# A two-layer recurrent and attention model with experts in one kernel: the order of the last pipeline ticks, of the choice of experts, and of layer 1's routing

## The chip, the cores and the metric

The kernel runs on one core of one Trainium2 chip. The metric is the device time of one execution in microseconds (us), and what is told is the median of several runs. Engines are TensorE (PE; its weight loads are PEld), VectorE (DVE), ScalarE (ACT), GpSimd (POOL) and SyncE (SP, which here issues the plain transfers).

## The reference, cut to what matters

The input holds 16 sequences of 256 tokens of 128 values, 4,096 tokens in all. Two layers follow each other. In each, an attention branch and an expert branch start from the same normalized rows and are joined.

```python
xn = layernorm(x)
s  = gated_linear_attention(xn)          # 4 heads, key width 128, value width 32, chunks of 64 tokens
g  = silu(experts_of_8(xn))              # top 2 of 8: (a * sigmoid(b)) @ Wo + bo, a|b = xn @ W1[e] + b1[e]
x  = x + s * g
xn = layernorm(x)
s  = causal_attention(xn)                # 16 heads of width 8
g  = silu(rmsnorm(experts_of_16(xn)))    # top 2 of 16: (tanh(xn @ mag[e]) * cos(softplus(xn @ freq[e]) + 0.1 + phase[e])) @ down[e]
x  = x + s * g
```

The weights of the two experts of a token come from a softmax over the router's logits.

## The kernel before

**Units.** The 4,096 tokens are 32 tiles of 128 rows, 16 blocks of 256 (one per sequence) and 8 row groups of 512. The experts work on rows sorted by expert: GpSimd scatters the normalized rows into a table in memory (`xs`), each group of 512 sorted rows is read back and put through one expert per tile of 128, and GpSimd scatters the results to `ys`, from where they are fetched in token order. Layer 0 has 18 such groups, layer 1 has 20 (there is room for tiles that are not full).

**Order.** Nothing plans the order. A function `walk` is run once for each engine with that engine's own set of steps, and each engine executes its steps in exactly this order. Between engines stand semaphores (`Sig`: `at(unit, step)` is the count to wait for). TensorE's results go into a ring of four banks of the accumulation memory, eight from `mha_begin` on: a matmul waits until the bank it takes next has been read.

**Ticks.** The gated linear attention runs as ticks: tick t computes the gates' logits of block t, the queries, keys and values of block t-1, the scores of block t-2, the outputs of block t-3, and the projection of block t-4. A tick has three parts, 0 to 2. Ticks 0 to 7 run beside the scatter of rows, ticks 8 to 19 beside the expert groups of layer 0; `TICKS` says which tick goes with which group, 0 being none. In an expert group g, `turn(0, g+1)` turns the next group's rows (TensorE L605; ScalarE's copy of the high half L1089, VectorE's of the low half L1605), `ffn0(g, 0)` and `ffn0(g, 1)` are two halves of expert matmuls (L650 to L652, each result as three products of high and low halves), with tanh on ScalarE (L1100) and the product on VectorE, and `ffn0(g, 2)` multiplies the group before down (L664) and adds its bias (VectorE L1624). In GpSimd's `experts0` the stores of a group's results (L1912) follow two groups later, behind a wait on the tick or on the expert matmuls, and `output_gates` multiplies the gated outputs of a tick's oldest block. Matmuls of a tick's scores stand at L519 and L524.

**Choice.** VectorE takes the logits as they come, one row group after another, and chooses in `choose(l, h)`: a maximum (L1393), a mask of the maximum (L1395), a tie-break (L1397, L1399), a strided write of the one-hot choice (L1401), and the same again for the second expert. It does so in two halves of 16 tiles, the first behind row group 4 in layer 0 and 3 in layer 1, the second behind row group 7:

```python
if h == (4, 3)[l] or h == 7:
    choose(l, h // 4 if h < 4 else h // 7)
```

TensorE's `route` counts the choices (L454), VectorE's `route` turns counts into slots (L1444, L1445), and `route_end` has three parts on VectorE: `experts_of_tiles` (which expert each sorted tile belongs to, L1456 to L1461; in layer 1 also the phases, L1463, behind a small matmul at L462), `weights_started` and `weights_ended` (L1467 to L1488).

**Layer 1 before its experts.** `join` fetches `ys`, adds it and normalizes (VectorE's first clearing L1726 stands here). The causal attention runs in rounds `mha(n, n+1)`, five to a block: three of scores (TensorE L768 to L775 and the row maxima's matmuls L748, VectorE's row maxima L1753, ScalarE's exponentials L1227) and two with the outputs. Rounds 0 to 19 run beside join and norm. Then come `route(1)` and its three ends; then 18 scatters with rounds 20 to 37, and, after every two or three of them, a step `mf(t)` that splits a piece of the layer's expert weights (512 KB; ScalarE L957, VectorE L1497) into two halves, and whose end lets SP load a further piece. The values' matmuls of the normalized rows stand at L719.

```python
do["route"](1)
for part in range(3):
    do["route_end"](1, part)
for t in range(7):
    for e in range(18 * t // 7, 18 * (t + 1) // 7):
        do["scatter"](1, e, 18)
        mha(20 + e, 21 + e)
    do["mf"](t)
```

Of the kernel before, what the change touches and what calls it, by code (L numbers as in the profile page):

```python
# [10 lines left out]
ALU = mybir.AluOpType  # L11
# [10 lines left out]
TICKS = (8, 9, 0, 10, 11, 0, 12, 13, 0, 14, 15, 0, 16, 0, 17, 0, 18, 19, 0)  # L22
# [46 lines left out]
def build(nc, A, out):  # L69
    with ExitStack() as ctx:  # L70
# [229 lines left out]
        def walk(do):  # L300
# [34 lines left out]
            for g in range(19):  # L335
                t = TICKS[g]
                if g + 1 < 18:
                    do["turn"](0, g + 1)
                if t:
                    do["gla"](t, 0)  # L340
                do["ffn0"](g, 0)
                do["ffn0"](g, 1)
                if t:
                    do["gla"](t, 1)
                do["ffn0"](g, 2)
                if t:
                    do["gla"](t, 2)
            do["mha_begin"]()
# [9 lines left out]
            for part in range(3):  # L358
                do["route_end"](1, part)
            for t in range(7):  # L360
                for e in range(18 * t // 7, 18 * (t + 1) // 7):
                    do["scatter"](1, e, 18)
                    mha(20 + e, 21 + e)
                do["mf"](t)
# [22 lines left out]
        def _(eng):  # L387
# [58 lines left out]
            def route(l):  # L446
                N, O = 64 * EXPERTS[l], one_hot[:, 0:64 * EXPERTS[l]]
                nh = N // 2
                eng.wait_ge(*chosen[l].at(1))
                eng.wait_ge(*set_dve.at(0, 4))  # L450
                for n, lhs in enumerate((trib, onesb)):
                    for i in range(2):
                        b = bank(("count", l, n, i), counts.at(l, 2 * n + i))
                        mm(b[:, 0:nh], lhs, O[:, nh * i:nh * i + nh]).then_inc(counted.sem, 1)  # L454

            def route_end(l, part):
                if l == 1 and part == 0:
                    b = bank(("table", l), routed[l].at(0, 22))
                    eng.wait_ge(*routed[l].at(0, 21))
                    eng.wait_ge(*ld["phase"].at(0))  # L460
                    for c in range(2):
                        i = mm(b[:, 80 * c:80 * c + 80], phe[0:16, 128 * c:128 * c + 128], RS[l]["oh"][0:16, :])  # L462
                    i.then_inc(tabled.sem, 1)
# [91 lines left out]
            def gla(t, part):  # L555
# [21 lines left out]
                else:  # L577
# [106 lines left out]
            def ffn0(g, part):  # L684
                if part < 2 and g < 18:
                    expert_up(0, g, 2 * part)
                    expert_up(0, g, 2 * part + 1)
                if g >= 1 and part == (1 if g == 17 else 2):
                    down0(g - 1)
# [175 lines left out]
        def _(eng):  # L865
# [58 lines left out]
            def spread(h):  # L924

                table(EXP_LN)
                eng.wait_ge(*chosen[0].at(h, 5))
                act(cexp[:, 128 * h:128 * h + 128], cexp[:, 128 * h:128 * h + 128], ACT.Exp).then_inc(chosen_exp.sem, 1)

            def route(l):  # L930
# [3 lines left out]
                eng.wait_ge(*chosen[l].at(1))  # L934
# [105 lines left out]
            def gla(t, part):  # L1040
# [28 lines left out]
                else:  # L1069
# [6 lines left out]
                    if at(t) and beside:  # L1076
                        gate_logs(t)
                    if at(t - 4):
                        attended(t - 4)

# [201 lines left out]
        def _(eng):  # L1282
# [75 lines left out]
            def logits_taken(l, g):  # L1358
                h, E = due(l, CHOOSE, g), EXPERTS[l]
                if h is not None:  # L1360
# [13 lines left out]
                    if h == (4, 3)[l] or h == 7:  # L1374
                        choose(l, h // 4 if h < 4 else h // 7)

            def choose(l, h):

                E, C, Z = EXPERTS[l], chosen[l], 16 * EXPERTS[l]
                sh = [128, 16, E]  # L1380
                L3 = RS[l]["cu"][:, Z * h:Z * h + Z].rearrange("p (t e) -> p t e", e=E)
                cand = RS[l]["to"][:, 0:Z].rearrange("p (t e) -> p t e", e=E)
                ix = RS[l]["ix"][:, 0:16]
                Oem = one_hot[:, 0:64 * E].rearrange("p (e k t) -> p e k t", e=E, k=2)
                tsh = slice(16 * h, 16 * h + 16)
                rv = bc(rev[l], 1, sh)
                eng.wait_ge(*l_moved.at(8 * l + 4 * h + 3))
# [3 lines left out]
                for k in range(2):  # L1391
# [11 lines left out]
                    if k == 0:  # L1403
                        if l == 0:
                            ce = cexp[:, Z * h:Z * h + Z].rearrange("p (t e) -> p t e", e=E)
                            tt(ce, L3, bc(mk, 2, sh), ALU.subtract).then_inc(C.sem, 1)
                            s += 1
# [42 lines left out]
            def experts_of_tiles(l):  # L1450
# [9 lines left out]
                if l == 1:  # L1460
                    step(ts(R["oh"], ef, part, None, ALU.is_equal), 21)  # L1461
                    eng.wait_ge(*tabled.at(0))
                    step(ts(pht, bank_of["table", l][:, 0:160], 0.1 + 1.5707963267948966, INV2PI, ALU.add, ALU.mult), 22)  # L1463

            def weights_started(l):
                E, z, k, step = EXPERTS[l], total, (21, 23)[l], step_of(routed[l])
                step(tt(RS[l]["q"], best[1], best[0], ALU.subtract), k)  # L1467
# [96 lines left out]
            def gated(b):  # L1564
                eng.wait_ge(*o_gate.at(b))
# [4 lines left out]
            def gla(t, part):  # L1570
# [26 lines left out]
                else:  # L1597
# [29 lines left out]
            def ffn0(g, part):  # L1627
                if part < 2 and g < 18:
                    hidden0(g, part)
                if part == 2 and g >= 1:  # L1630
                    biased0(g - 1)
# [171 lines left out]
        def _(eng):  # L1803
# [44 lines left out]
            def route(l):  # L1848
# [9 lines left out]
                eng.wait_ge(*chosen[l].at(1))  # L1858
# [56 lines left out]
            def experts0(g, part):  # L1915
                if part == 0 and g >= 2:
                    t = TICKS[g]
                    eng.wait_ge(*(att.at(t - 2, 0) if 0 < t < 18 else up[0].at(g, 1) if g < 18 else down[0].at(17)))
# [14 lines left out]
            def gla(t, part):  # L1933
                if part == (0 if t >= OUTPUTS_EARLY else 1) and 0 <= t - 4 < NB:
# [210 lines left out]
```

## Time and profile before

| what | value |
|---|---|
| median of 3 runs | 977.48 us (976.5 to 978.25) |
| the profiled execution's own time | 976.08 us |
| its span in the trace | 974.2 us |
| mean granted TensorE clock | 0.869 of full speed |
| busy: PE | 721.3 us, 74% of the span |
| busy: DVE | 653.4 us, 67% |
| busy: ACT | 610.7 us, 63% |
| busy: POOL | 447.7 us, 46% |

The profile is of one execution; its own time is 1.4 us below the median of the runs shown. Shares are means over the whole span. A time such as 226.68 is the start of an instruction in us from the span's start. Stages, as the trace shows them: layer 0's norm and choice to 37, route and its scatter to 156, layer 0's groups from there to 361, join and layer 1's norm with rounds 0 to 19 until 492, the choice until 499.5, route and its ends until 519.9, the scatter with rounds 20 to 37 until 621, layer 1's experts from there to 917, and the last join.

### The profile page before, as it was taken

To read this page: it belongs to the slowest core of one execution; us is meant where nothing else is said; L and a number is where in the kernel's file an instruction comes from. 1 tells how busy PE (TensorE), PEld (TensorE's weight loads), DVE (VectorE), ACT (ScalarE), POOL (GpSimd) and SP (SyncE) were. 2 spreads that over 40 slices of the span, in tenths; PEclk is the share of its full clock that TensorE was granted. 3 is DMA by queue.
4 is the path that set the end of the run, shared out by engine and by line. 5 is a ranking of instruction groups with operands and counts; after the bars stand their busy time and mean duration, and the time that the engine had idled before them with its cause. 6 is when DMAs were issued, how large, how long until landed. Compare 5 with 4: busy or idle time off the path is not lost.

```text
span 974.2 us, 20676 instructions
## 1 busy us (share of the span) xinstructions
PE 721.3 (74%) x7862; PEld 559.0 (57%) x7862; DVE 653.4 (67%) x1206; ACT 610.7 (63%) x1137; POOL 447.7 (46%) x468
## 2 busy tenths in 40 slices
PE   6747778798888970686927676787888888888670
PEld 5535557788788860454614444565666666666540
DVE  5767776676776536766676544576687688678547
ACT  5653646856866543674613434676878788788765
POOL 5475773233343472100006656223666666666632
PEclk8777998999999995777965778798999999999865
DMA  9811222021111217000005222200111111111073
GB/s 300 323 46 44 74 61 59 20 58 46 28 49 44 58 44 206 1 1 1 2 1 189 71 80 85 56 18 22 41 34 40 41 33 42 39 32 31 18 190 89
DMA packets 62355, 63.77 MB, mean 65 GB/s; under 512 B 7378, under 2 KB 52322, under 8 KB 62132
## 3 DMA queue, kind: packets, MB, share of 16 engines
q1 hardware_dynamic: 53300, 44.02, 15.6%
q0 software_dynamic: 8960, 18.43, 5.8%
q8 instruction: 65, 1.06, 0.5%
q14 instruction: 30, 0.25, 0.1%
HBM read 31.88 MB, written 30.55 MB: 64 GB/s over the span
## 4 chain that ended last, share of the span: by engine, by line
PE 24%; DVE 15%; ACT 13%; issue 9%; another core or an unknown queue 2%; POOL 2%; DMA 1%; SPq 0%; ACTq 0%; DVEq 0%; POOLq 0%
ACT arena L1227 4%; PE bank L710 4%; PE bank L775 3%; PE bank L787 3%; PE bank L680 2%; DVE arena L1753 2%; DVE arena L1660 2%; DVE arena L1640 2%; ACT L870 2%; DVE arena L1658 2%; PE bank L789 1%; ACT arena L1128 1%; PE bank L768 1%; PE bank L748 1%
## 5 line engine op out<-in xcount | busy, mean ns | idle before, releaser
L1912 POOL DMA_INDIRECT ys<-arena x152 | 164.0, 1079 | 214.2 <-DVE arena L1624 78.5
L1893 POOL DMA_INDIRECT xs<-arena x128 | 133.8, 1045 | 82.6 <-issue 31.4
L1227 ACT ACTIVATE arena<-bank 128x512 f32<-128x512 f32 x192 | 98.9, 599 | 82.3 <-PE bank L775 58.8
L1753 DVE TENSOR_REDUCE arena<-bank 128x2 bf16<-128x512 f32 (+1 forms) x192 | 119.4, 683 | 41.2 <-PE bank L748 37.0
L650 PE MATMUL bank<-arena 128*128 128x128 bf16 x608 | 106.6, 221 | 19.6 <-DVE arena L1605 13.3
L651 PE MATMUL bank<-arena 128*128 128x128 bf16 x608 | 106.6, 221 | 0.0
L652 PE MATMUL bank<-arena 128*128 128x128 bf16 x608 | 106.6, 220 | 0.0
L1741 DVE SCALAR_TENSOR_TENSOR arena<-arena,bank 128x512 bf16<-128x512 bf16 x64 | 46.1, 746 | 71.1 <-ACT arena L1200 61.5
L870 ACT ACT_TABLE_LOAD x70 | 89.8, 1283 | 1.2
L650 PEld LDWEIGHTS bank<-arena 128*128 x608 | 59.4, 98 | 23.9 <-issue 13.2
L710 PE MATMUL bank<-arena 128*128 128x256 f32 x256 | 68.3, 415 | 0.9 <-issue 0.9
L651 PEld LDWEIGHTS bank<-arena 128*128 x608 | 60.0, 99 | 0.2
L652 PEld LDWEIGHTS bank<-arena 128*128 x608 | 59.9, 98 | 0.0
L710 PEld LDWEIGHTS bank<-arena 128*128 128x128 f32 x256 | 51.5, 212 | 9.6 <-issue 2.6
L1844 POOL TENSOR_TENSOR arena<-arena 128x4 f32<-128x4 f32 x16 | 16.2, 1011 | 88.8 <-DVE arena L1330 81.3
L1949 POOL TENSOR_TENSOR arena<-arena 128x1024 f32<-128x1024 f32 x19 | 44.8, 2357 | 20.4 <-ACT arena L1137 18.3
L680 PE MATMUL bank<-arena 128*128 x320 | 41.8, 286 | 13.6 <-POOL arena L1949 11.7
L745 PE MATMUL bank<-arena 32*128 32x256 bf16 (+1 forms) x512 | 22.9, 273 | 38.4 <-DVE arena L1741 15.0
L499 PE MATMUL bank<-arena 128*128 128x256 bf16 x128 | 38.1, 298 | 16.5 <-issue 8.7
L680 PEld LDWEIGHTS bank<-arena 128*128 128x128 f32 x320 | 39.6, 200 | 16.7 <-issue 16.1
L1200 ACT ACTIVATE arena<-bank 128x512 bf16<-128x512 f32 x64 | 36.6, 606 | 18.6 <-PE bank L710 17.4
L1944 POOL TENSOR_TENSOR arena<-arena 128x512 f32<-128x512 f32 x40 | 40.6, 1035 | 10.6 <-DVE arena L1660 10.6
(232 smaller groups left out, 1981.0 us busy)
## 6 DMA issues: line engine op xcount, KB each, us to landing
xs<-arena SPq DMA_DIRECT2D x19, 516.0 KB, 7.5
arena<-xs SPq DMA_DIRECT2D x38, 258.0 KB
arena<-ys SPq DMA_DIRECT2D x32, 256.0 KB, 5.1
arena<-in_MF SPq DMA_DIRECT2D x8, 512.0 KB
ys<-arena POOLq DMA_INDIRECT x152
arena<-in_x SPq DMA_DIRECT2D x8, 256.0 KB, 6.3
arena<-in_W SPq DMA_DIRECT2D x8, 256.0 KB, 2.8
xs<-arena POOLq DMA_INDIRECT x128
```

Of the source, the lines that this page charges most:

```text
L650: mm(o, hi, b[:, 0, c4], stop=False)
L651: mm(o, hi, b[:, 1, c4], start=False, stop=False)
L652: i = mm(o, lo, b[:, 0, c4], start=False)
L680: i = mm(k[:, 128 * j:128 * j + 128], tb[g % 2][:, h0:h0 + 128], D, start=(c == 0), stop=(c == 1))
L710: j = mm(k[:, 256 * z:256 * z + 256], Wqk[:, c:c + 128], xnT[:, 256 * b:256 * b + 256])
L870: eng.preload_act_table_set(name)
L1227: act(PT[kt_][:, i, gs[0]:gs[0] + len(gs), :], bank_of["s2", b, n, i][:, :].rearrange("p (g q) -> p g q", q=w), ACT.Exp, scale=8 ** -0.5). ...
L1741: stt(T, hiT[n % 2], low_of[n // 2], bank_of["qk1", b, n][:, :], ALU.mult, ALU.add).then_inc(m_qk_moved.sem, 1)
L1753: red(negM[b % 2][:, u, 32 * i + gs[0]:32 * i + gs[0] + len(gs)], kv_, op=ALU.max, negate=True).then_inc(m_max.sem, 1)
L1893: eng.indirect_dma_start(xs[l][:, :], bass.IndirectOffsetOnAxis(ap=slot_i[l][:, m:m + 1], axis=0), xrow[:, t, :], None).then_inc(rows_move ...
L1912: eng.indirect_dma_start(ys[l][:, :], bass.IndirectOffsetOnAxis(ap=yid[g % 4][:, j:j + 1], axis=0), y[:, 128 * j:128 * j + 128], None).the ...
L1949: tt(T, T, U, ALU.mult).then_inc(f1_h.sem, 1)
```

## The change

It has four parts. (1) `choose` works on three pieces of tiles, 0 to 15, 16 to 27 and 28 to 31, behind row groups 4, 6 and 7 in layer 0 and 3, 6 and 7 in layer 1; counts and sums of exponentials wait for the pieces that they need. (2) Ticks 8 to 16 go with every second expert group of layer 0, and ticks 17 to 19 stand behind the last group. A tick beside the groups gets a fourth part, at the head of the next group: on ScalarE `attended` and `gate_logs` move there from part 2. Group 16's down matmuls and bias come ahead of the expert matmuls' place in step 17, the gating of blocks 13 to 15 goes from GpSimd to VectorE, and the last step's stores don't wait for a tick. (3) In layer 1 the experts of tiles are placed behind rounds 20 and 21, the weights behind rounds 22 to 24; the phases' matmul and its use go with the weights. (4) The pieces of `mf` move: none behind the first two stretches of rounds, two at once in the fourth and sixth.

```diff
-TICKS = (8, 9, 0, 10, 11, 0, 12, 13, 0, 14, 15, 0, 16, 0, 17, 0, 18, 19, 0)
+GATED_LATE = 13
+CHOICES = ((4, 6, 7), (3, 6, 7))
+TICKS = (8, 0, 9, 0, 10, 0, 11, 0, 12, 0, 13, 0, 14, 0, 15, 0, 16, 0, 0)
...
                     do["turn"](0, g + 1)
+                if g and TICKS[g - 1]:
+                    do["gla"](TICKS[g - 1], 3)
                 if t:
                     do["gla"](t, 0)
...
                 if t:
                     do["gla"](t, 2)
+            for t in (17, 18, 19):
+                for part in range(4):
+                    do["gla"](t, part)
             do["mha_begin"]()
...
             do["route"](1)
-            for part in range(3):
-                do["route_end"](1, part)
             for t in range(7):
                 for e in range(18 * t // 7, 18 * (t + 1) // 7):
                     do["scatter"](1, e, 18)
                     mha(20 + e, 21 + e)
-                do["mf"](t)
+                for part in ((0,), (1, 2), (), (), (), (), ())[t]:
+                    do["route_end"](1, part)
+                for c in ((), (), (0,), (1, 2), (3,), (4, 5), (6,))[t]:
+                    do["mf"](c)
             do["mf"](7)
...
-                eng.wait_ge(*chosen[l].at(1))
+                eng.wait_ge(*chosen[l].at(2))
...
-                if l == 1 and part == 0:
+                if l == 1 and part == 1:
                     b = bank(("table", l), routed[l].at(0, 22))
...
-                if g >= 1 and part == (1 if g == 17 else 2):
+                if g >= 1 and part == (0 if g == 17 else 2):
                     down0(g - 1)
...
-                eng.wait_ge(*chosen[0].at(h, 5))
+                eng.wait_ge(*chosen[0].at(2 * h, 5))
...
                     if at(t - 3) and beside:
                         outputs_scale(t - 3)
-                    if at(t) and beside:
-                        gate_logs(t)
+                    if at(t - 4) and not beside:
+                        attended(t - 4)
+                elif beside:
                     if at(t - 4):
                         attended(t - 4)
+                    if at(t):
+                        gate_logs(t)
...
-                    if h == (4, 3)[l] or h == 7:
-                        choose(l, h // 4 if h < 4 else h // 7)
+                    if h in CHOICES[l]:
+                        choose(l, CHOICES[l].index(h))
...
+                t0, t1 = ((0, 16), (16, 28), (28, 32))[h]
+                n, zs = t1 - t0, slice(E * t0, E * t1)
+                sh = [128, n, E]
...
             def gated(b):
+                if b >= GATED_LATE:
+                    eng.wait_ge(*o_rs.at(b))
+                    tt(ors[b % 2], ors[b % 2], s_all[:, 2 * b:2 * b + 2, :].rearrange("p t d -> p (t d)"), ALU.mult).then_inc(o_gate.sem, 1)
...
-                    eng.wait_ge(*(att.at(t - 2, 0) if 0 < t < 18 else up[0].at(g, 1) if g < 18 else down[0].at(17)))
+                    if g < 18:
+                        eng.wait_ge(*(att.at(t - 2, 0) if t else up[0].at(g, 1)))
                     store(0, g - 2, 1)
...
-                if part == (0 if t >= OUTPUTS_EARLY else 1) and 0 <= t - 4 < NB:
+                if part == (0 if t >= OUTPUTS_EARLY else 1) and 0 <= t - 4 < GATED_LATE:
                     output_gates(t - 4)
```

## Rows read from the trace of the kernel before

**Rows 1.** Chain that ended last, 499 to 525: start, us, what.

```profile
501.44 15.38 issue
```

**Rows 2.** VectorE in order of time: start, us, line, tiles, [idle before].

```profile
32.44 0.29 DVE L1393 TENSOR_REDUCE arena<-arena 128x16 f32<-128x128 f32 x1
...
36.33 0.73 DVE L1401 TENSOR_TENSOR arena<-arena 128x128 bf16<-128x128 f32 x1
...
518.40 0.19 DVE L1467 TENSOR_TENSOR arena<-arena 128x32 f32<-128x32 f32 x1
```

**Rows 3.** VectorE in order of time, layer 1's last logits and choice.

```profile
481.11 2.48 DVE L1753 TENSOR_REDUCE arena<-bank 128x2 bf16<-128x512 f32 x4 [0.81 <-PE bank L748]
...
492.59 0.42 DVE L1393 TENSOR_REDUCE arena<-arena 128x16 f32<-128x256 f32 x1
...
498.20 1.30 DVE L1401 TENSOR_TENSOR arena<-arena 128x256 bf16<-128x256 f32 x1
```

**Rows 4.** TensorE in order of time, the values of a row group.

```profile
482.91 0.61 PE L719 MATMUL bank<-arena 128*128 128x128 f32 x4
```

**Rows 5.** ScalarE in order of time, an expert group without a tick.

```profile
229.69 0.59 ACT L1089 ACTIVATE arena<-bank 128x512 bf16<-128x512 f32 x1
230.30 1.28 ACT L870 ACT_TABLE_LOAD   x1
231.59 0.60 ACT L1100 ACTIVATE arena<-bank 128x512 f32<-128x512 f32 x1
```

**Rows 6.** TensorE in order of time, layer 0's groups, with and without a tick.

```profile
173.77 0.65 PE L605 MATMUL bank<-arena 128*128 128x128 f32 x4
...
226.68 0.66 PE L605 MATMUL bank<-arena 128*128 128x128 f32 x4
...
231.15 0.22 PE L650 MATMUL bank<-arena 128*128 128x128 bf16 x1 [1.73 <-DVE arena L1605]
...
232.49 2.00 PE L664 MATMUL bank<-arena 128*128 128x128 f32 x16
...
234.33 0.60 PE L605 MATMUL bank<-arena 128*128 128x128 f32 x4
...
248.94 0.66 PE L605 MATMUL bank<-arena 128*128 128x128 f32 x4
```

**Rows 7.** TensorE in order of time, the later groups of layer 0.

```profile
309.63 0.60 PE L605 MATMUL bank<-arena 128*128 128x128 f32 x4
...
330.53 1.95 PE L519 MATMUL bank<-arena 128*128 128x128 f32 x16
...
358.61 2.02 PE L664 MATMUL bank<-arena 128*128 128x128 f32 x16
```

**Rows 8.** VectorE in order of time, a late bias instruction and the first clearing.

```profile
320.64 0.67 DVE L1624 TENSOR_TENSOR arena<-bank,arena 128x512 f32<-128x512 f32 x1
...
370.79 0.30 DVE L1726 MEMSET arena<- 128x128 uint32 x2 [9.43 <-DMA ys<-arena]
```

**Rows 9.** Chain that ended last, 366 to 375: layer 0's last store.

```profile
368.41 2.24 DMA ys<-arena
```

**Rows 10.** VectorE in order of time, from layer 1's route to its rounds.

```profile
512.51 0.82 DVE L1456 TENSOR_TENSOR arena<-arena 128x640 f32<-128x640 f32 x1
...
516.46 0.26 DVE L1461 TENSOR_SCALAR arena<-arena 128x80 f32<-128x80 f32 x1
...
519.91 2.48 DVE L1753 TENSOR_REDUCE arena<-bank 128x4 bf16<-128x512 f32 x4
...
532.29 2.48 DVE L1753 TENSOR_REDUCE arena<-bank 128x2 bf16<-128x512 f32 x4
...
543.80 1.22 DVE L1497 TENSOR_TENSOR arena<-arena 128x1024 bf16<-128x1024 f32 x1
```

**Rows 11.** GpSimd in order of time, the last write of layer 1's scatter.

```profile
611.45 0.96 POOL L1893 DMA_INDIRECT xs<-arena  x1 [0.30 <-issue]
```

**Rows 12.** ScalarE in order of time, one of three such waits.

```profile
549.92 2.07 ACT L1227 ACTIVATE arena<-bank 128x512 f32<-128x512 f32 x4 [6.85 <-remote]
```

More of the change, by code:

```diff
@@ L576, in gla @@
                         values(t - 1)
-                else:
+                elif part == 2:
                     if at(t - 3) and not beside:
@@ L933, in route @@
                     eng.wait_ge(*varied1.at(NG - 1))
-                eng.wait_ge(*chosen[l].at(1))
+                eng.wait_ge(*chosen[l].at(2))
                 for n, dst in enumerate(("cu", "to")):
@@ L1068, in gla @@
                         decays(t - 1)
-                else:
+                elif part == 2:
                     if at(t - 3) and not beside:
@@ L1373, in logits_taken @@
                            ALU.add).then_inc(l_moved.sem, 1)
-                    if h == (4, 3)[l] or h == 7:
-                        choose(l, h // 4 if h < 4 else h // 7)
+                    if h in CHOICES[l]:
+                        choose(l, CHOICES[l].index(h))
             def choose(l, h):
[L1379 to L1383, printed above, removed]
+                E, C = EXPERTS[l], chosen[l]
+                t0, t1 = ((0, 16), (16, 28), (28, 32))[h]
+                n, zs = t1 - t0, slice(E * t0, E * t1)
+                sh = [128, n, E]
+                L3 = RS[l]["cu"][:, zs].rearrange("p (t e) -> p t e", e=E)
+                cand = RS[l]["to"][:, 0:n * E].rearrange("p (t e) -> p t e", e=E)
+                ix = RS[l]["ix"][:, 0:n]
                 Oem = one_hot[:, 0:64 * E].rearrange("p (e k t) -> p e k t", e=E, k=2)
-                tsh = slice(16 * h, 16 * h + 16)
+                tsh = slice(t0, t1)
                 rv = bc(rev[l], 1, sh)
-                eng.wait_ge(*l_moved.at(8 * l + 4 * h + 3))
+                eng.wait_ge(*l_moved.at(8 * l + t1 // 4 - 1))
                 if h:
@@ L1404, in choose @@
                         if l == 0:
-                            ce = cexp[:, Z * h:Z * h + Z].rearrange("p (t e) -> p t e", e=E)
+                            ce = cexp[:, zs].rearrange("p (t e) -> p t e", e=E)
                             tt(ce, L3, bc(mk, 2, sh), ALU.subtract).then_inc(C.sem, 1)
@@ L1461, in experts_of_tiles, with weights_started @@
                     step(ts(R["oh"], ef, part, None, ALU.is_equal), 21)
+            def weights_started(l):
+                E, z, k, step = EXPERTS[l], total, (21, 23)[l], step_of(routed[l])
+                if l == 1:
                     eng.wait_ge(*tabled.at(0))
                     step(ts(pht, bank_of["table", l][:, 0:160], 0.1 + 1.5707963267948966, INV2PI, ALU.add, ALU.mult), 22)
-            def weights_started(l):
-                E, z, k, step = EXPERTS[l], total, (21, 23)[l], step_of(routed[l])
                 step(tt(RS[l]["q"], best[1], best[0], ALU.subtract), k)
@@ L1596, in gla @@
                         gate_sigmoids(t)
-                else:
+                elif part == 2:
                     if at(t - 1):
@@ L1629, in ffn0 @@
                     hidden0(g, part)
-                if part == 2 and g >= 1:
+                if g >= 1 and part == (0 if g == 17 else 2):
                     biased0(g - 1)
@@ L1857, in route @@
                         eng.memset(b, 0.0).then_inc(set_pool.sem, 1)
-                eng.wait_ge(*chosen[l].at(1))
+                eng.wait_ge(*chosen[l].at(2))
                 eng.memset(RS[l]["onesc"], 1.0).then_inc(routed_ones.sem, 1)
```

## Prediction

> **What bounds the kernel now.** I read the busy time by stage first: no engine is full anywhere, so the time is a sum of stages, each with its own chain, and a part of the change is worth what it takes off the chain of its own stage. Then I read the chain that ended last. It shows one hole of its own in layer 1: 15.38 us of "issue" [rows 1], in which TensorE has counted the choices and stands until VectorE has placed the tiles' experts. Last I read each engine in order of time around every edit, to see who waits for whom.
>
> **Layer 0's choice in three pieces.** VectorE is behind here, not the logits: the second choice begins at 32.44, right behind the first, with three copies of logits already due, and runs to 37.06 without a gap, 4.62 us for 12 instructions over 128 elements a partition [rows 2]. The counts, the remaining silus and the first gates stand behind it. The change makes two pieces of it, 96 and 32 elements. An instruction over 128 elements takes 0.29, one over 32 takes 0.19 [rows 2]; with the gap of 0.04 that is 0.22 to 0.33 each, and the strided pick (0.73 at 128, 1.30 at 256 [rows 2, 3]) goes at 4.45 ns an element. So 96 elements cost 3.95 and 32 cost 2.8: 6.75 in place of 4.62, +2.1 us. Bounds: 0 if cost went with the elements alone, +4.6 if a small instruction cost as much as a large one. The row at 32 elements lies nearer the fixed cost, so I take **+2.1**. The small last piece saves nothing, since the middle one isn't off the path.
>
> **Layer 1's choice in three pieces.** The last choice runs from 492.59 to 499.50, 6.91 us over 256 elements, right behind the last logits [rows 3]. With 64 elements it takes 8 times 0.24, two picks of 0.44 and a masking of 0.3: 3.2 us. But 192 elements (5.7 us by the same rates) now stand behind the logits of row group 6, in front of the row maxima that begin at 481.11 [rows 3]. Those slip to 486.0. The values' matmul that needs the first maxima's bank ran at 482.91 [rows 4]; it now waits for 486.7, 3.8 us, and everything down to the last logits is one chain behind it. 3.8 lost, 3.7 won: **+0.1**, from -3.7 (the slip is hidden) to +2.5 (all 5.7 on the path).
>
> **Ticks one to two groups, three behind the last group.** Group by group, an empty group (no tick) behind a tick takes TensorE from 226.68 to 234.33, and the tick group behind it to 248.94: 22.26 for one tick in two groups [rows 6]. Before, three groups held two ticks. In the empty group TensorE stands 1.73 for the second half of its expert matmuls, because ScalarE reaches the next group's rows only at 229.69, behind the gates' exponentials and the copy [rows 5, 6]. The new fourth part puts these behind the rows, so that wait goes. What is late next: the down matmul at 232.49 needs the bank of the first tanh, which starts at 231.59 behind a table load [rows 5, 6]; ScalarE's work ahead of it is the same in another order. So an empty group wins only 0.15, not 1.73, and two groups take 22.1. The first group that differs is group 1, with its next rows turned at 173.77 [rows 6]; from there seven pairs of 22.1 and one empty group of 7.5: group 16 begins at 336.0. Its bias instruction ends 11.68 later, as in the old group 12, which also held tick 16 behind an empty group (309.63 to 321.31 [rows 7, 8]): 347.7, some 6 us ahead of the old group 16, which stood one tick and an empty group behind that.
>
> These are given back. Counted from group 16's rows: projection of block 12 ends at +14.6, expert matmuls 1.5 to +16.7, two downs of 2.0 [rows 7] with half a group, tanh and product between them to +23.4, scores 3.0 (16 matmuls in 1.95 [rows 7] and 8 more) to +26.3, then square, mean, table load, log and exp for block 14, the same for block 15, its gates, projection and copy, some 16 short instructions of 0.4 to 0.7 in a row: +34.5. That is 370.5. The last stores of POOL (ten of 1.26 [rows 11], then 2.24 to land [rows 9]) land at 366.9, earlier. The fetch waits for both, and layer 1's first clearing on VectorE with it; that was at 370.79 [rows 8], when the stores had landed at 370.65 [rows 9]. So what set the fetch changes from POOL's stores to ticks 17 to 19, and the time hardly: **-0.2**. The gating that goes from POOL to VectorE for blocks 13 to 15 is one of the short instructions in this sum for the last two; nothing covers it there. Bounds: -6 if each pair also won half of what is left of the 1.73 (0.8, seven times), +4 if the tail's matmuls run at the lower of TensorE's two clocks.
>
> A switch of tables is weighed here. The tail has one on its path: the load lasts 1.28 and the next instruction starts 1.29 after it began [rows 5]. The Trainium skill (ScalarE: Activation LUTs, What ACT_TABLE_LOAD costs) puts a drain of about 1.38 us beside the load. By the row the tail ends at 370.5, by the page at an estimated 371.9; the trace shows no such gap, so the row decides.
>
> **Layer 1's experts of tiles and weights behind rounds of scores.** From 512.51 to 516.72 VectorE places tiles' experts, until 519.91 it makes the weights, waiting for TensorE and ScalarE in it [rows 10]. Now round 20's maxima start at 512.5 in place of 519.91, on matmuls that TensorE did from 501.5 in the hole [rows 1]: 512.5 to 515.0. Round 21's matmuls need the last bank of these, so its maxima come at 516.0 to 518.5; then the experts of tiles, 4.2, to 522.8; round 22's maxima end at 525.3, where they ended at 534.77 [rows 10]: 9.5 ahead. TensorE does not stand for this, its round 22 is ready by 521. Behind round 24 come the weights, 2.1 without the waits, in place of a 1.22 step of MF weights [rows 10]: 8.6 ahead. The two MF steps that left the early rounds come later as second ones behind rounds 29 and 34, 1.22 each on the same chain: **-6.2** at the first expert matmul. The scatter follows: POOL starts it at the same time, its 64 writes need 81 us at 1.26 each, and it ended at 612.41 [rows 11] after standing for rounds, so it has some 17 us to give. SP issues the weights' loads 16 us later, behind round 24; round 26 needs the first some 9 us after. Bounds: -11 to +4, from what these loads do (below).
>
> **Sum.** +2.1 + 0.1 - 0.2 - 6.2 = -4.2 us. The profiled execution took 976.08 (span 974.2), so 971.9; the median of the runs is 1.40 higher, 977.48, which gives **973.3**. The moved pool wait of group 18 and the removed one cost nothing: POOL has stores queued there anyway.
>
> **Rivals.** (a) *The standing with a load goes.* Three times, in the first round behind an odd MF step, ScalarE stands 6.85 for something that the trace puts down to none of its engines [rows 12]; I suspect the loads of MF weights that such a step sets off. Behind round 24 no MF step remains, and the loads move to other rounds: one or two of the three vanish, -4.6 more: 968.7. Against it: rounds 30 and 35 get two loads each. (b) *Nothing to speak of.* VectorE's waits in the rounds come back: if of the 8.6 only 3 are left, because the MF steps in pairs and the late loads each hold a round, the sum is -1: 976.5. For it: if VectorE's wait is for scores and not for itself, work taken from it moves only the waits. (c) *Slower: the late loads stop the rounds.* 3 MB (two MF pieces and the down weights) now come in the middle of rounds 25 to 27, where before they met rounds 20 to 22 with VectorE behind. If each MF piece stops ScalarE as those three did [rows 12], one costs 6.85 and makes the sum +2.7, two 13.7 and +9.5; in the middle +6.1, 983.6. It decides from 4.2 us on. Against it: rounds 20 to 22 show no such stand under the same 3 MB. (d) *The early end doesn't come:* that the choices' last small pieces shorten nothing is in my sum already; if both did as meant (-1.8 and -3.7) the time is 965.
>
> **Chances.** Forecast 0.45 (its own range 969.5 to 976.5), (a) 0.18, (b) 0.19, (c) 0.13, (d) 0.05. 0.2% (2 us) is about what a measurement of this kernel can tell from no change, so "faster" is below 975.5: nearly all of the forecast with (a) and (d), 0.64; the same 0.20; slower, (c) and a little of (b), 0.16. The range leaves out (d) and the upper half of (c): 966.5 to 980.5.
>
> **What the new profile would show.** Layer 0's scan behind the counts two us later; tick groups only at every second group, with no wait of expert matmuls for the rows' low part; the fetch released by ScalarE's last copy, not by a store; the last choice of layer 1 ending within 1.5 of where the stages before put it; rounds 20 to 24 some 9 us earlier against the counts, the hole of 15.38 cut to about 11.5 but for its first round filled; the first expert matmul of layer 1 about 6 earlier. I am wrong if the middle choices hide, if the pairs of groups differ from 22.1 by more than half a us (eight times that counts), or if the MF loads stop the rounds where they come now.

## The result and the profile after

| | median, us | range | runs |
|---|---|---|---|
| kernel before | 976.5 | 971.7 to 978.72 | 10 |
| changed kernel | 984.38 | 979.86 to 990.21 | 10 |

The ratio is 1.0084 (95% interval 1.0058 to 1.0109): the change makes the kernel 8.2 us slower (5.7 to 10.6). I had forecast 4.2 us faster, and the time lies above my range.

Line numbers have moved: TensorE's turn of rows L605 is L613, the maxima's matmuls L748 are L756, the last scores L775 are L783; ScalarE's exponentials L1227 are L1238; VectorE's maxima L1753 are L1770; GpSimd's scatter L1893 is L1910 and its stores L1912 are L1929.

**Layer 0's choice**, VectorE in order of time (start, us, line, tiles), the middle piece's first and the last piece's first and last instruction:

```profile
32.26 0.25 DVE L1406 TENSOR_REDUCE arena<-arena 128x12 f32<-128x96 f32 x1
...
36.34 0.19 DVE L1406 TENSOR_REDUCE arena<-arena 128x4 f32<-128x32 f32 x1
...
38.75 0.30 DVE L1414 TENSOR_TENSOR arena<-arena 128x32 bf16<-128x32 f32 x1
```

The two pieces, with one copy of logits now between them, run from 32.26 to 39.05, where one piece ran from 32.44 to 37.06 [rows 2]: 6.8 in place of 4.6.

**Layer 1's choice**, VectorE in order of time: logits of row group 6, the middle piece, row maxima, logits of row group 7, the last piece.

```profile
487.67 0.22 DVE L1383 TENSOR_TENSOR arena<-bank,arena 128x64 f32<-128x64 f32 x1 [0.46 <-PE bank L419]
487.93 0.35 DVE L1406 TENSOR_REDUCE arena<-arena 128x12 f32<-128x192 f32 x1
...
492.63 1.01 DVE L1414 TENSOR_TENSOR arena<-arena 128x192 bf16<-128x192 f32 x1
493.27 2.42 DVE L1770 TENSOR_REDUCE arena<-bank 128x2 bf16<-128x512 f32 x4
...
505.31 0.21 DVE L1383 TENSOR_TENSOR arena<-bank,arena 128x64 f32<-128x64 f32 x1
...
508.39 0.44 DVE L1414 TENSOR_TENSOR arena<-arena 128x64 bf16<-128x64 f32 x1
```

From the logits of group 6 to those of group 7 it takes 17.64. Before, they stood at 480.08 and 492.34, 12.26 apart, and they are 12.3 apart in every other profile with the old choice of layer 1. So the middle piece costs 5.4 of its 5.7; the last piece gives back 3.6 (508.83 less 505.31, against 499.50 less 492.34).

TensorE in order of time shows where the 5.4 come from: the values' matmul and the eight matmuls behind it, in the changed kernel, then those eight in the kernel before.

```profile
493.95 0.71 PE L727 MATMUL bank<-arena 128*128 128x128 f32 x4 [3.28 <-DVE arena L1770]
494.55 3.68 PE L718 MATMUL bank<-arena 128*128 128x256 f32 x8
```

```profile
483.36 1.89 PE L710 MATMUL bank<-arena 128*128 128x256 f32 x8
```

The values' matmul starts 6.28 behind the logits of group 6, where it started 2.83 behind them [rows 4]: it slips by 3.45. In this slip TensorE stands 3.28, and then its clock falls: the granted clock is 0.59 of full speed from 494.00 to 498.20, mostly the lower of its two levels, where it was 1.00 before. The eight matmuls take 3.68 in place of 1.89, another 1.8.

**The ticks behind the last group**, the chain that ended last (start, us, what) from the scores of the last blocks to the fetch:

```profile
362.80 2.02 PE bank L672 x16
364.82 1.79 PE bank L527 x16
366.61 0.91 PE bank L532 x8
367.56 2.54 another core or an unknown queue
370.13 0.40 ACT arena L1032
...
377.50 0.39 ACT arena L1046
377.91 0.36 SPq L2073
```

ScalarE's last copy, no longer a store, releases the fetch, as forecast; but at 377.91, where it was 370.79 [rows 8]. Of these 7.1 us, 4.4 stand already at layer 0's first expert matmul (table below). In the middle of the chain stand 2.54 us that the profile gives to none of its engines.

**Layer 1's scatter**, ScalarE in order of time, the exponentials of rounds 21 and 22; then TensorE's last scores of round 22 and the matmuls that it started behind them; then the first and the last write of GpSimd's first run, and the write behind it:

```profile
529.05 2.07 ACT L1238 ACTIVATE arena<-bank 128x512 f32<-128x512 f32 x4 [5.35 <-PE bank L783]
...
542.07 2.06 ACT L1238 ACTIVATE arena<-bank 128x512 f32<-128x512 f32 x4 [10.46 <-remote]
```

```profile
535.51 2.17 PE L783 MATMUL bank<-arena 128*128 128x512 bf16 x4 [0.36 <-issue]
...
539.24 3.70 PE L718 MATMUL bank<-arena 128*128 128x256 f32 x8
```

```profile
522.10 1.06 POOL L1910 DMA_INDIRECT xs<-arena  x1 [12.07 <-DVE arena L1458]
...
539.23 0.96 POOL L1910 DMA_INDIRECT xs<-arena  x1 [0.30 <-issue]
542.42 0.95 POOL L1910 DMA_INDIRECT xs<-arena  x1 [2.23 <-remote]
```

Here is the main reading. ScalarE's exponentials of round 22 wait in the code for nothing but the four matmuls of L783. By their rows these end at 537.68. ScalarE starts at 542.07, and the profile writes "remote", as it finds no instruction that ends then. TensorE's results were late by 4.4 us, and they came 1.9 us after GpSimd's run of 14 writes had ended at 540.19. The trace's record of semaphore updates has the four that these matmuls send at 542.05 to 542.15, so ScalarE was not the late one; and TensorE had meanwhile started other matmuls, as its row at 539.24 shows. Whether the results or only their signals were late, the trace doesn't tell. The Trainium skill (Perfetto Trace Analysis, Tensor Engine Instruction) says that the end of a TensorE row is computed from the instruction's size and not observed; this agrees with rows that end at 537.68 and a consumer that gets its data at 542.07.

On the chain that ended last, the pieces that the profile gives to none of its engines add up to 20.6 us between the choice and layer 1's first expert matmul before the change, and to 22.4 in the changed kernel. The order has moved these waits and not taken them away.

The stages, each the distance between the starts or ends of the rows named, for the kernel before, for its program a second time, for the parts alone and for the changed kernel:

| from ... to | before | again | ticks | order | choices | changed |
|---|---|---|---|---|---|---|
| start to end of layer 0's choice | 37.1 | 36.6 | 37.2 | 36.7 | 39.6 | 39.1 |
| to layer 0's first expert matmul | 126.4 | 128.4 | 128.1 | 128.0 | 128.5 | 128.9 |
| to layer 1's first clearing (the fetch) | 207.3 | 209.7 | 215.0 | 208.6 | 208.8 | 210.2 |
| to the end of layer 1's choice | 128.7 | 125.9 | 125.8 | 125.9 | 131.5 | 130.8 |
| to the first write of the scatter | 13.3 | 13.3 | 13.3 | 13.3 | 13.3 | 13.3 |
| to layer 1's first expert matmul | 108.9 | 109.0 | 112.1 | 110.0 | 113.2 | 107.9 |
| to the end | 352.6 | 352.5 | 353.7 | 353.0 | 354.0 | 352.5 |

An untouched stage differs by 2 to 4 us between profiles: 126.4 to 128.5 in the second row, 108.9 to 113.2 in the sixth for the old order, and in the fourth 125.8 to 129.1 in the eight profiles of this study that have layer 1's old choice there. So single differences of that size prove nothing; the timed runs below decide.

### The profile page after: what moved, and what is told of

It reads as the page before. It is cut to its first block, busy times and chain, and to the rows that moved or that the text cites. A ratio compares the mean times of both kernels' runs of the same rounds, so it can differ in the third digit from the quotient of the medians.

```text
span 982.5 us, 20698 instructions
## 1 busy us (share of the span) xinstructions
PE 732.5 (75%) x7862; PEld 564.6 (57%) x7862; DVE 654.9 (67%) x1232; ACT 606.7 (62%) x1134; POOL 444.4 (45%) x465
## 4 chain that ended last, share of the span: by engine, by line
PE 20%; DVE 19%; ACT 13%; issue 8%; another core or an unknown queue 3%; DMA 1%; POOL 0%; SPq 0%; ACTq 0%; DVEq 0%
PE bank L718 4%; ACT arena L1238 4%; DVE arena L1770 3%; PE bank L795 3%; PE bank L688 2%; PE bank L783 2%; ACT L878 2%; DVE arena L1677 2%; DVE arena L1657 2%; DVE arena L1675 1%; DVE arena L1758 1%; PE bank L797 1%; ACT arena L1139 1%; ACT arena L1211 1%
## 5 line engine op out<-in xcount | busy, mean ns | idle before, releaser
L1929 POOL DMA_INDIRECT ys<-arena x152 | 163.5, 1076 | 228.7 <-DVE arena L1641 87.4
L1910 POOL DMA_INDIRECT xs<-arena x128 | 134.3, 1049 | 81.1 <-issue 32.1
L1238 ACT ACTIVATE arena<-bank 128x512 f32<-128x512 f32 x192 | 99.2, 601 | 88.7 <-PE bank L783 52.9
L1770 DVE TENSOR_REDUCE arena<-bank 128x2 bf16<-128x512 f32 (+1 forms) x192 | 119.2, 682 | 37.6 <-PE bank L756 31.9
L658 PE MATMUL bank<-arena 128*128 128x128 bf16 x608 | 108.1, 222 | 11.1 <-DVE arena L1576 5.2
L659 PE MATMUL bank<-arena 128*128 128x128 bf16 x608 | 108.1, 222 | 0.0
L660 PE MATMUL bank<-arena 128*128 128x128 bf16 x608 | 108.1, 222 | 0.0
L718 PE MATMUL bank<-arena 128*128 128x256 f32 x256 | 72.1, 432 | 0.9 <-issue 0.9
L718 PEld LDWEIGHTS bank<-arena 128*128 128x128 f32 x256 | 53.2, 219 | 11.7 <-issue 4.1
L1631 DVE SCALAR_TENSOR_TENSOR arena<-arena,bank 128x512 f32<-128x512 f32 x36 | 24.1, 686 | 40.6 <-issue 20.6
L688 PEld LDWEIGHTS bank<-arena 128*128 128x128 f32 x320 | 41.1, 207 | 17.0 <-issue 16.4
L1211 ACT ACTIVATE arena<-bank 128x512 bf16<-128x512 f32 x64 | 36.6, 607 | 20.1 <-PE bank L718 16.8
```

What stands on the lines that cost most here:

```text
L658: mm(o, hi, b[:, 0, c4], stop=False)
L659: mm(o, hi, b[:, 1, c4], start=False, stop=False)
L660: i = mm(o, lo, b[:, 0, c4], start=False)
L688: i = mm(k[:, 128 * j:128 * j + 128], tb[g % 2][:, h0:h0 + 128], D, start=(c == 0), stop=(c == 1))
L718: j = mm(k[:, 256 * z:256 * z + 256], Wqk[:, c:c + 128], xnT[:, 256 * b:256 * b + 256])
L1211: act(hiT[n % 2], bank_of["qk1", b, n][:, :], ACT.Copy).then_inc(m_qk_hi.sem, 1)
```

## The experiments

**Ticks alone.** Kernel before with the new `TICKS`, the fourth part, the ticks behind the last group and what goes with them; choices and layer 1 as before.

```diff
-TICKS = (8, 9, 0, 10, 11, 0, 12, 13, 0, 14, 15, 0, 16, 0, 17, 0, 18, 19, 0)
+TICKS = (8, 0, 9, 0, 10, 0, 11, 0, 12, 0, 13, 0, 14, 0, 15, 0, 16, 0, 0)
```

> The kernel before with the ticks alone (every second group, a fourth part, three ticks behind the last group). Theory A (GpSimd's back-to-back indirect writes hold TensorE's results, so the ticks behind the last group run slowly beside the last stores): 2 to 4 us slower than before, with the fetch of layer 1 released by ScalarE's last copy and some 3 us later than before against the start of the groups. Theory B (that loss in the profile was a chance of the clock): within 1 us of before, as predicted (-0.2).

Ratio 1.0029 (1.0004 to 1.0054), 2.9 us slower (0.4 to 5.3): theory A, though the low end of the interval lies within the 1 us of theory B. In the profile the fetch comes 7.7 later than before against the first expert matmul, more than the 3 that theory A gave. The chain that ended last shows the place:

```profile
359.73 11.11 another core or an unknown queue
370.84 0.02 issue
370.86 0.02 ACT arena L1020
```

the matmuls whose results ScalarE takes there:

```profile
364.82 1.06 PE L532 MATMUL bank<-arena 128*128 128x128 f32 x8
```

and GpSimd beside it, the first and the last of eight stores in one run:

```profile
359.33 0.96 POOL L1929 DMA_INDIRECT ys<-arena  x1 [1.21 <-DVE arena L1641]
...
368.35 0.96 POOL L1929 DMA_INDIRECT ys<-arena  x1 [0.30 <-issue]
```

ScalarE stands 10.6 us for TensorE while the eight stores run, and goes on 1.5 us after they end. About half of this stand is TensorE's own work (5.6 in the changed kernel in the same place); the rows of L532 end at 365.88 and ScalarE starts at 370.86, so the results are 5.0 late.

**Layer 1's order alone.**

```diff
-            for part in range(3):
-                do["route_end"](1, part)
...
-                do["mf"](t)
+                for part in ((0,), (1, 2), (), (), (), (), ())[t]:
+                    do["route_end"](1, part)
+                for c in ((), (), (0,), (1, 2), (3,), (4, 5), (6,))[t]:
+                    do["mf"](c)
```

> The kernel before with layer 1's order alone (experts of tiles and weights behind rounds of scores, weight pieces moved). Theory A (in this stage GpSimd's 64 writes set the pace, as TensorE's results come late while they run back to back): 0 to 2 us faster, and the first expert matmul of layer 1 comes no more than 2 us earlier against the counts. Theory B (the prediction: VectorE's place in the order sets it): 5 to 7 us faster.

Ratio 0.9982 (0.9956 to 1.0007), 1.8 us faster, between 4.3 faster and 0.7 slower. The 6.2 that I forecast are outside. In its profile the scatter begins with a run of 14 writes too, and ScalarE stands 10.56 in round 22, as in the changed kernel.

**Choices alone.**

```diff
-                    if h == (4, 3)[l] or h == 7:
+                    if h in CHOICES[l]:
```

> The kernel before with the choices in three pieces alone. The prediction: layer 0 +2.1, layer 1 +0.1, so 2.2 us slower. The rival, from the trace after (all of the middle choice lies on the chain): layer 0 +2.1, layer 1 +1.7, so 3.8 us slower.

Ratio 1.0051 (1.0028 to 1.0074), 5.0 us slower. The 2.2 of the prediction are just outside; of the two expectations the trace's is nearer. Layer 0's choice ends 2.7 us later than the mean of the four profiles with the old one (36.9), so some 2.3 are left for layer 1's. The three parts add up to +6.1; the whole gave +8.2 (5.7 to 10.6).

**Scatter written behind the rounds.** This was meant to take GpSimd's writes out of the rounds, and did not.

```diff
                 for e in range(18 * t // 7, 18 * (t + 1) // 7):
-                    do["scatter"](1, e, 18)
                     mha(20 + e, 21 + e)
                 do["mf"](t)
+            for e in range(18):
+                do["scatter"](1, e, 18)
```

> The kernel before with layer 1's 18 stretches of scatter put behind rounds 20 to 37 instead of between them, so that no write of GpSimd runs beside a round. The whole gets longer by the writes' 81 us less what the rounds win. Theory A (the writes hold TensorE): the 18 rounds take at most 4.7 us each (before: 97.5 us from the first maxima to the last exponentials, 5.4 each), and no result of TensorE comes more than 1 us after the end of its record. Theory B (the rounds have this pace by themselves, the late results are the rounds' own): 5.2 to 5.5 us each, with the same late results.

977.04 us, in a single execution, as are the times below that stand without a ratio. GpSimd has no other step in this stage, so moving the scatter in `walk` changes no engine's program; its pace comes from its own waits on the rounds. It is the kernel before a second time (column "again"). The three stands of ScalarE, 6.85, 6.88 and 6.81 in the first profile [rows 12 has one], are there again with 6.91, 6.92 and 6.92, so they are no chance.

**Scatter held until round 37 is done**, by GpSimd's own wait:

```diff
+                if l == 1 and i == 0:
+                    eng.wait_ge(*fifth_multiplied(37))
-                if i >= 2:
-                    eng.wait_ge(*(part_multiplied(i - 2) if l == 0 else fifth_multiplied(20 + i - 2)))
+                if i >= 2 and l == 0:
+                    eng.wait_ge(*part_multiplied(i - 2))
```

> The kernel before, where GpSimd starts layer 1's scatter only when TensorE has done round 37, so that no write runs beside rounds 20 to 37. The whole gets longer by some 70 us. Theory A (GpSimd's back-to-back writes hold TensorE's results): the 18 rounds go at 4.7 us each or less (before: 97.5 us from the first maxima to the last exponentials, 5.4 each), the three stands of ScalarE of 6.8 us are gone, and no result of a round's matmuls comes more than 1.5 us behind its record. Theory B (the rounds have this pace, and the stands come from the loads of the weight pieces): 5.2 us each or more, and the three stands stay.

1,037.33 us. VectorE's first maxima, then ScalarE's exponentials of rounds 25 and 37:

```profile
521.12 2.48 DVE L1762 TENSOR_REDUCE arena<-bank 128x4 bf16<-128x512 f32 x4
```

```profile
542.80 1.57 ACT L1230 ACTIVATE arena<-bank 128x512 f32<-128x512 f32 x3 [2.16 <-PE bank L778]
...
593.12 2.06 ACT L1230 ACTIVATE arena<-bank 128x512 f32<-128x512 f32 x4 [1.13 <-PE bank L778]
```

Eighteen rounds take 74.1 us (595.18 less 521.12), 4.1 each, against 5.4 before with the same loads of weight pieces beside them. Where ScalarE stood 6.85 in round 25 [rows 12] it stands 2.16, and the releaser is TensorE by name. On the chain no piece of these rounds is left without an engine, against 20.6 us before. Theory A holds; the loads, which I had suspected, don't cause the stands. Not all of the 23 us are the stands: TensorE, which stood less, was also granted a higher clock in these rounds, 0.90 of full speed against 0.75, and was busy 61.4 us in place of 73.7. How much of that is on the chain was not measured.

**Scatter free**, GpSimd's 64 writes in one run:

```diff
-                if i >= 2:
-                    eng.wait_ge(*(part_multiplied(i - 2) if l == 0 else fifth_multiplied(20 + i - 2)))
+                if i >= 2 and l == 0:
+                    eng.wait_ge(*part_multiplied(i - 2))
```

> The kernel before, where GpSimd's writes of layer 1's scatter wait for no round: 64 writes in one run of some 81 us. Theory A: TensorE's results come late during the whole run, the rounds beside it go at 6 us each or more, and the stage up to the first expert matmul of layer 1 is not shorter than before (109 us), rather 3 to 8 us longer. Theory B (GpSimd's writes and the rounds don't touch each other, GpSimd only waits for rounds): the rounds keep 5.4 us, the scatter ends 17 us earlier and the first expert matmul comes 2 to 5 us earlier.

1,028.77 us, ratio 1.0548 (1.0519 to 1.0578): 53 us slower, in the direction of theory A and far beyond its size. GpSimd's first and last write, TensorE's last scores of round 21 and its first matmuls after a long stand, and ScalarE before and in round 21:

```profile
513.60 1.50 POOL L1902 DMA_INDIRECT xs<-arena  x1 [12.06 <-DVE arena L1450]
...
594.89 0.96 POOL L1902 DMA_INDIRECT xs<-arena  x1 [0.30 <-issue]
```

```profile
531.93 1.03 PE L778 MATMUL bank<-arena 128*128 128x256 bf16 x4
...
597.00 0.62 PE L748 MATMUL bank<-arena 32*128 32x256 bf16 x8 [53.38 <-issue]
```

```profile
530.42 0.38 ACT L1245 ACTIVATE arena<-bank 128x256 f32<-128x256 f32 x1 [1.04 <-remote]
596.26 0.60 ACT L1230 ACTIVATE arena<-bank 128x512 f32<-128x512 f32 x1 [65.45 <-remote]
```

The matmuls' rows end at 532.96. ScalarE gets their results at 596.26, 0.4 us after GpSimd's last write ended at 595.85, and 63.3 after the rows. TensorE itself issued nothing for 53 us, up to 597.00, but this follows from the late results: its next matmuls wait in the code for banks, among them one that ScalarE's exponentials have to read, and they start 0.14 us after the first of these exponentials ends at 596.86.

**Plain writes beside the rounds.** The held kernel, with 64 plain writes of GpSimd, 128 rows of 512 bytes each, beside the rounds; the indirect ones stay behind round 37. The plain ones are extra transfers that the result doesn't need.

```diff
                 if l == 1 and i == 0:
+                    eng.wait_ge(*routed[l].at(0, 14))
+                    for m in range(64):
+                        eng.wait_ge(rows_moved[m % 16].sem, 64 + 16 * (m // 16))
+                        eng.dma_start(ys[1][128 * m:128 * m + 128, :], xrow[:, m % 32, 0:128]).then_inc(rows_moved[m % 16].sem, 16)
                     eng.wait_ge(*fifth_multiplied(37))
```

> The kernel with the scatter behind round 37, and beside rounds 20 to 37 a run of 64 plain writes of GpSimd (128 rows of 512 bytes into a table that is written again later; an extra transfer that the result doesn't need). Theory A1 (any back-to-back transfers issued by GpSimd hold TensorE): ScalarE stands tens of us in one piece beside that run, as with the 64 indirect writes in one run (65), and the kernel takes 1,070 us or more. Theory A2 (only indirect ones, with their offsets read from on-chip memory): the rounds keep 4.1 to 4.4 us and the kernel takes 1,034 to 1,042 us.

1,038.8 us. GpSimd's first 32 plain writes (the last ends at 548.19), and ScalarE's exponentials of rounds 25 and 37:

```profile
512.45 17.09 POOL L1885 DMA_DIRECT2D ys<-arena  x32 [12.26 <-DVE arena L1450]
```

```profile
540.79 1.57 ACT L1230 ACTIVATE arena<-bank 128x512 f32<-128x512 f32 x3 [2.16 <-PE bank L778]
...
590.22 2.06 ACT L1230 ACTIVATE arena<-bank 128x512 f32<-128x512 f32 x4 [1.93 <-PE bank L778]
```

Theory A2: the exponentials of round 25 start 41.6 us behind the end of the choice, 42.0 in the held kernel, with the same stand of 2.16, and here too no piece of the chain in these rounds is without an engine. Not transfers as such and not GpSimd's issuing, but the indirect writes delay TensorE's results.

**The tail without stores.** The changed kernel, its last six stores of layer 0 behind the last copy:

```diff
+                if part == 0 and g == 18:
+                    eng.wait_ge(*s0_done.at(NB - 1))
```

> The changed kernel, where GpSimd's last six stores of layer 0 wait for the last tick's copy on ScalarE, so that they don't run beside ticks 17 to 19. The fetch then comes later by the stores behind the ticks, some 8 us. Theory A: from the last turned rows to that copy 34 to 36 us (37.8 with the stores beside it in the changed kernel). Theory B (the tail is long by itself): 37 to 39 us.

986.79 us. TensorE's last turned rows and ScalarE's last copy:

```profile
339.46 0.60 PE L613 MATMUL bank<-arena 128*128 128x128 f32 x4
```

```profile
374.43 0.38 ACT L1046 ACTIVATE arena<-bank 128x256 f32<-128x256 f32 x1 [1.52 <-PE bank L560]
```

35.35 us from the one to the end of the other, within theory A; 37.8 in the changed kernel and 42.1 in the kernel with the ticks alone, whose eight stores ran as one. My working had 34.5. Of the 2.5 between this kernel and the changed one, 1.8 are a late result: in the changed kernel the rows of L547 end at 368.29 and ScalarE starts at 370.13, here it starts 0.07 behind them. The other 0.7 lie behind it, where TensorE's granted clock is 0.73 of full speed in the changed kernel (372 to 378) and 1.00 here (370 to 375).

**One piece.** Layer 1's new order, and each choice in one piece behind the last row group.

```diff
-CHOICES = ((4, 6, 7), (3, 6, 7))
+CHOICES = ((7,), (7,))
```

> The kernel before with layer 1's new order and each choice in one piece behind the last row group: the other way from three pieces. If a piece in the middle of a stage lies on the chain, as the trace after says (5.4 of 5.7 us of layer 1's middle piece), the earlier piece is won and the longer last one lost: layer 0 -2.3 (6.9 in place of twice 4.6), layer 1 -1.7 (11.5 at the end in place of 6.9 and 6.3 before), and with the order's -1.8 the kernel is 4 to 7 us faster than before. If earlier pieces are hidden, layer 0 is +2.3 and layer 1 +4.6, so 4 to 6 us slower.

Ratio 1.0006 (0.9986 to 1.0026): neither. By the stages, layer 0's choice ended at 39.78, 2.9 later (its earlier piece was hidden), and layer 1's stage took 125.1 (125.0 and 124.6 in the two kernels below that also have one piece there), against 125.8 to 129.1 with two.

**Earlier waits.** In the kernel before, a stretch of writes waits for the round just ahead:

```diff
-fifth_multiplied(20 + i - 2)
+fifth_multiplied(20 + i - 1)
```

> The kernel before, where each of the 18 stretches of layer 1's scatter waits for the round just ahead of it in place of the one ahead of that, so that GpSimd's runs of writes get shorter (3 or 4, never 7 or 8). Theory A (a longer run holds TensorE more than its own length costs): the three stands of ScalarE of 6.8 us fall under 5, the stage from the first write to the last goes from 99.7 to between 90 and 98, and the kernel is 2 to 8 us faster. Theory B (GpSimd's standing is what the stage costs, its 64 writes being 81 of its 99.7 us): GpSimd stands longer, and the kernel is 3 to 10 us slower.

Ratio 1.0031 (1.0012 to 1.005), 3.0 us slower. By its time this is nearer theory B. But it is no test of theory A, since the runs did not get shorter (7, 7, 7, 3, 8, 10, 4, 3, 7, 8 writes), as the last rounds of a block end close together, and the stands stayed (6.82, 5.20, 6.81).

**Mixed, and without the earlier waits.** Layer 1's new order, layer 0's choice in two pieces, layer 1's in one; first with the earlier waits, then without.

```diff
-CHOICES = ((4, 6, 7), (3, 6, 7))
+CHOICES = ((4, 7), (7,))
```

> The kernel before with layer 1's new order, layer 1's choice in one piece (layer 0's in two as before) and the shorter runs of writes. By the stage times so far the order gives 2 and the one piece about 0.7; with theory A of the shorter runs 5 to 10 us faster than before in all, with theory B of them 0 to 8 us slower.

Ratio 0.9964 (0.9945 to 0.9982), 3.5 us faster: less than theory A of the shorter runs gives, and not slower, as theory B has it.

> The kernel with layer 1's new order, layer 1's choice in one piece and layer 0's in two, GpSimd's waits as before: what of the mixed kernel's gain (0.9964) is left without the earlier waits. The one-piece kernel lost about 2.9 us in layer 0's choice by its stages and came out even, so without that it is 2 to 4 us faster than before if the waits give nothing; 0 to 1 us faster if the gain came from the waits.

Ratio 0.9956 (0.9936 to 0.9975), 972.43 us against 976.88: 4.3 us faster than the kernel before (2.4 to 6.3), with the lowest ratio of all kernels here. Its interval covers the ratio of the mixed kernel, so no gain of the earlier waits is shown.

## Why the prediction was wrong

- **Layer 0's choice, +2.1:** right; against the mean of 36.9 it ended 2.2 later in the changed kernel and 2.7 in the choices alone.
- **Layer 1's choice, +0.1:** mis-sized. The slip of the values' matmul was 3.45 where I had 3.8, but the middle piece cost 5.4: I had no term for TensorE's clock, which fell behind the stand and made the next eight matmuls 1.8 longer. The last piece gave 3.6 where I had 3.7: +1.8 in all. The timed choices leave 2.3 for it. This is inside my bound of +2.5.
- **Ticks, -0.2:** the groups were right: from the rows turned at 178.20 to those at 340.07 it took 161.9 against my 162.2 (seven pairs and one empty group). The tail was wrong, 37.8 where I had 34.5. I had asked whether the stores land before the fetch, not what they do to TensorE meanwhile. Without the stores beside it the tail takes 35.35. The bound of +4 that I gave was for the clock; of the 2.5 that the stores cost the clock has 0.7, the late result 1.8.
- **Layer 1's order, -6.2:** wrong; alone -1.8. I had put the pace of these rounds on VectorE, and written that GpSimd "has some 17 us to give". VectorE's work did move: round 21's maxima ended 19.2 and the experts of tiles 23.3 behind the end of the choice, where I had 19.0 and 23.3. But GpSimd then ran 14 writes without a stop, and TensorE's results of round 22 came 4.4 us late; round 22's exponentials, which I wanted some 9 us ahead against the counts, were 1.2 ahead (33.2 us behind the end of the choice, against 34.4). Layer 1's first expert matmul came 1.0 earlier against the choice, not 6. The late results in the trace of before [rows 12] were the sign. I saw that no engine released them, and suspected the loads.
- **Rivals:** (b) named the effect in layer 1 (VectorE's work taken away moves only the waits), with the wrong cause. (c), the loads as what stops the rounds, falls: the held kernel has the same loads and no such stand. That its middle, 983.6, lies near the measured 984.4 is luck. None of the three signs by which I wanted to know that I was wrong came: the middle piece of layer 1 was not hidden, the pairs of groups kept their time, and no run shows a load that stopped the rounds. The step that failed stood under none of them. My sum also took the small gains of four stages as independent of each other and of GpSimd.
- **The table load on the tail:** it starts at 370.53 and the next instruction at 371.82, 1.29 later, as in [rows 5]. The drain that the Trainium skill (ScalarE: Activation LUTs, What ACT_TABLE_LOAD costs) puts beside a load doesn't show here either, so the row was the right choice.

What stays open is why indirect writes delay TensorE's results, and why a run of 64 keeps them back for 63 us while layer 0's scatter, with runs of its own, lets the ticks go on. The length of the run alone doesn't settle it: in the tail of the changed kernel the late result stands beside a run of four stores. That some stages of one program differ by 2 to 4 us between executions was not traced further, nor the 2 us by which the whole exceeds the sum of its parts, which their intervals allow.

## What to carry to other kernels

A wait whose releaser the profile cannot name is a finding, not noise: look at what every other engine issues in that stretch, above all at GpSimd's indirect transfers. Before work is taken off a chain, ask what will run more densely for it. Where work is put in front of TensorE, count its slower matmuls behind the stand too: here 1.8 us behind 3.28. And a piece of work that is put in the middle of a pipeline saves at the end only what it doesn't cost there; measure the same stage in more than one profile before a few us are built on.

## What the runs showed of the hardware

Beside runs of GpSimd's indirect writes, 1.26 us each, TensorE's results came late: 4.4 us behind 14 writes, 5.0 beside 8 stores, 63 beside 64. Sixty-four plain writes of GpSimd of nearly the same size, some 0.54 us each, delayed nothing. Inside the run of 64 VectorE still took four row maxima, at 541.66 to 549.36, as their results came one by one. After a stand of 3.28 us TensorE's granted clock fell to 0.59 for the next 4.2 us, and eight matmuls took 3.68 in place of 1.89.
